# First attention of a two-layer kernel: two heads in lockstep in the 64-row halves of the array

## The chip, the cores and the metric

The kernel runs on one core of one Trainium2 chip. The metric is the device time of one execution in microseconds (us), the median of several executions. Lower is better.

## The reference

The input x is 4 sequences of 2048 tokens with 256 features. The first layer adds a gated recurrence and an attention to x, and the second layer adds a causal attention and a gated feed-forward. The change touches only the attention of the first layer:

```
dist = softmax(mean over tokens of (x @ Wr + br));  top_idx = the 4 best of 16 heads of each sequence
Qk, Kk, Vk = the queries, keys and values of those heads, each times the gate g of its head
scores = einsum('bksd,bktd->bkst', Qk, Kk) / sqrt(64)
attn = softmax(scores, axis=-1)
out = einsum('bkst,bktd->bksd', attn, Vk)        # then out @ Wo + bo
```

There are 4 sequences x 4 heads = 16 (sequence, head) pairs, called units, of 2048 queries, 2048 keys and 64 features per head. This attention has no mask, so all 2048 x 2048 scores of a unit are computed.

## The kernel before, in words

The program is a row of stages that run one after the other: recurrence, route, project0, attend0 (the first attention), between, attend1 (the second attention) and close. Each engine has its own in-order list of instructions, written by hand, and semaphores join the lists. `pipelined` writes a loop with its edges: `body(at)` is called once for each block t, and `at(2)`, `at(1)`, `at(0)` and `at(-1)` are the blocks two ahead, one ahead, current and just finished (`far`, `mid`, `cur`, `prev`). The order inside `body` is the order of the work.

In attend0 a block is 512 queries of one unit. So there are 4 blocks per unit and 64 blocks. The 2048 keys are 16 key tiles of 128 (`KT`), and `x` runs over them. A block needs:

- Maxima. `chunk` (L698) multiplies 128 queries by 512 keys with the high parts of both into one of three PSUM banks (`chunk_ps`), 16 times. VectorE reduces each bank to a maximum (`read`, L815). This is done two blocks ahead, one chunk and one read beside each key tile. VectorE takes the maximum over all keys, negated (L880). TensorE turns it into a row (L747), VectorE copies the row (L867), and SyncE writes it by DMA as one more row of the queries (L673), against a row of ones among the keys.
- Scores. For each key tile two matmuls (L736) add up high x high, high x low, low x high and the negated maximum. The 64 features of the three products, 192 rows, stand as 96 rows in `ka`/`qa` and 97 rows in `kb`/`qb`. The scores stand transposed, 128 keys x 512 queries, in one of three banks (`score_ps`). The matmuls of tile x wait until the exponential of tile x - 3 has read its bank (`before`, L734).
- Exponentials. ScalarE writes exp(scale * score) to one of 8 buffers (`probs`, `RING`, L778).
- Weighted sums. `pv` (L706) multiplies the values of a tile (128 keys x 64 features) by the exponentials in plain 32-bit floats. Even tiles go to PSUM partitions 0 to 63 and odd ones to 64 to 127 of one bank (`pv_ps`). `VALUES_AT` puts them in batches of 2, 4, 4 and 4 tiles behind key tiles 4, 8, 12 and 15, with the last two behind.
- Sums of the exponentials. GpSimd adds 11 of the 16 tiles (L801), VectorE the other 5 (L832), and VectorE adds both (L839).
- Finish. ScalarE copies `pv_ps` to `u` (L782). Beside key tiles 4 to 7 of the next block TensorE turns `u` and adds its two halves with the matrix `fold` (L722), and sums over the partitions with a column of ones (L723). VectorE divides (L843 to L848) and SyncE stores the output.

The keys, queries and values of the next unit are loaded by nine DMAs (`load`), into the other of two sides.

## Time and profile before

| | us |
|---|---|
| median of 3 runs | 4293.97 |
| lowest and highest run | 4264.47, 4295.19 |
| span of the profiled execution | 4287.0 |
| first to last score matmul of attend0 | 432.0 to 1815.8 |

The list of runs does not mark which one was profiled, so its own device time is known only by the span, from its first to its last instruction, which is 6.97 us below the median of the runs. Times in the rows further down are counted from the start of the span. The profile's first part gives the busy time of each engine. A page of it cuts the span into 40 slices of 107 us. Below it stand lines by engine and operation, and the timeline. PE is TensorE, PEld its weight loads, DVE VectorE, ACT ScalarE, POOL GpSimd and SPq SyncE's DMA queue. A 32-bit float matmul is recorded as two instructions, so `pv` of one tile is two records. The recorded duration of a matmul reaches beyond the start of the next one, so the spacing of starts, and not the duration, says how fast TensorE goes.

### The profile page before, as it was taken

The numbers are of one execution on the slowest core, as the hardware profiler recorded it, in microseconds if no ns is written. First come the engines' busy times: TensorE is split into PE (matmuls) and PEld (weight loads), VectorE is DVE, ScalarE is ACT, GpSimd is POOL, SyncE is SP. The second block draws the span as 40 slices with busy tenths as digits, with TensorE's granted clock in tenths as the row PEclk, the third lists the DMA queues.
The fourth block names the chain that finished last, engine by engine and source line by source line (L and its number), as shares of the span: only waits on it lengthen the run. The fifth ranks groups of instructions, "written<-read, shape, count | busy, mean of one in ns | idle before, by whom it ended". The sixth has DMA issues, their size and how long they took to land. (4 is left out here: it accounts for less than half of the span.)

```text
span 4287.0 us, 81390 instructions
## 1 busy us (share of the span) xinstructions
PE 3941.9 (92%) x20496; PEld 1989.4 (46%) x20496; DVE 3158.5 (74%) x6537; ACT 2368.2 (55%) x4299; POOL 1390.9 (32%) x1837
## 2 busy tenths in 40 slices
PE   7576999999999999979996999999999999999998
PEld 3265555555555555557774233333333333333326
DVE  7655787777777777647775888887878787887851
ACT  7632555555555555523331466666667676676672
POOL 1100556565666656634442111111111111111110
PEclk9887999999999999989997799999999999999999
DMA  4366211122111311045545223323322122223207
GB/s 143 104 225 233 71 41 42 42 66 52 42 42 43 75 42 41 7 140 172 169 160 128 43 45 45 45 46 45 46 37 39 32 42 40 46 46 47 46 6 239
DMA packets 304725, 323.14 MB, mean 75 GB/s; under 512 B 135162, under 2 KB 253050, under 8 KB 296058
## 3 DMA queue, kind: packets, MB, share of 16 engines
q1 hardware_dynamic: 304250, 317.57, 30.3%
q8 instruction: 206, 3.38, 0.4%
q14 instruction: 269, 2.20, 0.2%
HBM read 182.89 MB, written 125.83 MB: 72 GB/s over the span
## 5 line engine op out<-in xcount | busy, mean ns | idle before, releaser
L1483 ACT ACTIVATE attend_probs<-attend_score_ps 128x512 f32<-128x512 f32 (+3 forms) x2560 | 1203.4, 541 | 653.9 <-PE attend_score_ps L1438 645.1
L1527 DVE TENSOR_REDUCE attend_part<-attend_chunk_ps 128x1 f32<-128x512 f32 x1536 | 991.2, 682 | 88.4 <-PE attend_chunk_ps L1409 84.7
L778 ACT ACTIVATE attend_probs<-attend_score_ps,attend_scale_u 128x512 f32<-128x512 f32 x1024 | 700.9, 688 | 539.6 <-PE attend_score_ps L736 497.6
L1409 PE MATMUL attend_chunk_ps<-attend_ks,attend_qs 96*128 96x512 bf16 (+3 forms) x2560 | 915.8, 365 | 76.5 <-DMA attend_v<-v 36.4
L1438 PE MATMUL attend_score_ps<-attend_qs,attend_ks 97*128 97x512 bf16 (+3 forms) x2560 | 892.5, 356 | 46.5 <-issue 22.7
L819 DVE TENSOR_REDUCE attend_part<-attend_chunk_ps 128x1 f32<-128x512 f32 x1024 | 675.1, 683 | 296.5 <-PE attend_chunk_ps L703 296.1
L801 POOL TENSOR_TENSOR attend_sum_p<-attend_sum_p,attend_probs 128x512 f32<-128x512 f32 x576 | 761.5, 1322 | 311.6 <-ACT attend_probs L778 272.5
L1511 POOL TENSOR_SCALAR_AFFINE_SELECT attend_probs<-attend_probs 128x128 f32<-128x128 f32 x1024 | 295.7, 292 | 1591.7 <-ACT attend_probs L1483 1569.7
L1532 DVE CUSTOM_DVE_ANT_0 attend_masked_out<-attend_chunk_ps,program_upper 128x128 f32<-128x128 f32 (+3 forms) x1024 | 490.6, 486 | 233.2 <-PE attend_chunk_ps L1409 217.3
L1409 PEld LDWEIGHTS attend_chunk_ps<-attend_ks,attend_qs 96*128 96x128 bf16 x2560 | 249.9, 98 | 856.5 <-DVE attend_part L1527 409.1
L1421 PE MATMUL attend_pv_ps<-attend_probs,attend_v 128*32 128x512 f32 (+3 forms) x5120 | 610.7, 549 | 0.5 <-POOL attend_probs L1511 0.5
L711 PE MATMUL attend_pv_ps<-attend_probs,attend_v 128*64 128x512 f32 x2048 | 495.9, 605 | 0.0
L736 PE MATMUL attend_score_ps<-attend_qa,attend_ka 96*128 96x512 f32 x1024 | 452.9, 442 | 9.0 <-issue 8.8
L703 PE MATMUL attend_chunk_ps<-attend_ka,attend_qa 96*128 96x512 f32 x1024 | 418.9, 414 | 26.9 <-DMA attend_v<-v 24.5
L736 PE MATMUL attend_score_ps<-attend_qb,attend_kb 97*128 97x512 f32 x1024 | 407.9, 398 | 0.0
L1438 PEld LDWEIGHTS attend_score_ps<-attend_qs,attend_ks 97*128 97x128 bf16 x2560 | 251.1, 99 | 219.0 <-ACT attend_probs L1483 60.2
L736 PEld LDWEIGHTS attend_score_ps<-attend_qa,attend_ka 96*128 96x128 f32 x1024 | 195.7, 191 | 199.9 <-issue 167.0
L703 PEld LDWEIGHTS attend_chunk_ps<-attend_ka,attend_qa 96*128 96x128 f32 x1024 | 198.9, 195 | 100.5 <-DVE attend_part L819 32.0
L801 POOL TENSOR_TENSOR attend_sum_p<-attend_probs 128x512 f32<-128x512 f32 x64 | 81.8, 1277 | 480.5 <-ACT attend_probs L778 302.9
L711 PEld LDWEIGHTS attend_pv_ps<-attend_probs,attend_v 128*64 128x64 f32 x2048 | 124.2, 136 | 232.2 <-issue 175.1
L832 DVE TENSOR_TENSOR attend_sum_v<-attend_sum_v,attend_probs 128x512 f32<-128x512 f32 x192 | 208.8, 1088 | 14.2 <-ACT attend_probs L778 10.0
L736 PEld LDWEIGHTS attend_score_ps<-attend_qb,attend_kb 97*128 97x128 f32 x1024 | 194.9, 190 | 23.1
(200 smaller groups left out, 4101.0 us busy)
## 6 DMA issues: line engine op xcount, KB each, us to landing
parts<-between_parts SPq DMA_DIRECT2D x96, 256.0 KB, 2.5
attend_qs<-parts SPq DMA_DIRECT2D x96, 256.0 KB, 8.2
attend_ks<-parts SPq DMA_DIRECT2D x96, 256.0 KB, 18.1
qk_hi<-project_hi SPq DMA_DIRECT2D x32, 512.0 KB, 4.2
qk_lo<-project_lo SPq DMA_DIRECT2D x32, 512.0 KB, 5.4
o<-attend_out SPq DMA_DIRECT2D x128, 128.0 KB, 2.0
v<-between_vs SPq DMA_DIRECT2D x64, 256.0 KB, 3.6
attend_v<-v SPq DMA_DIRECT2D x16, 1024.0 KB, 23.9
```

Of the source, the lines that this page charges most:

```text
L703: e.matmul(chunk_ps[:, x % CBANKS], qa[:, s.side, s.q * BLOCK + j * P:s.q * BLOCK + (j + 1) * P], ka[:, s.side, kc * BLOCK:(kc + 1) * BLOC ...
L711: e.matmul(pv_ps[half, :], v[:, s.side, x], probs[:, x % RING], start=(x < 2), stop=(x >= KT - 2))\
L736: mm = e.matmul(score_ps[:, x % BANKS], k_[:, cur.side, x * P:(x + 1) * P], q_[:, cur.side, cur.q * BLOCK:(cur.q + 1) * BLOCK], start=(hal ...
L778: e.activation(probs[:, x % RING], score_ps[:, x % BANKS], ACT.Exp, scale=scale_u[:, s.side:s.side + 1]).then_inc(exp_done, 1)
L801: e.tensor_tensor(sum_p[:], a, probs[:, x % RING], ALU.add).then_inc(added_p, 1)
L819: e.tensor_reduce(part[:, x // QB, x % QB:x % QB + 1], chunk_ps[:, x % CBANKS], AX.X, ALU.max).then_inc(chunk_read, 1)
L1409: e.matmul(chunk_ps[:, n % CBANKS, 0:width], qs[0:R, s.slot, h, tile:tile + P], ks[0:R, s.slot, h, kc * BLOCK:kc * BLOCK + width], start=T ...
L1421: mm = e.matmul(pv_ps[h * HV:(h + 1) * HV, off:], v[:, s.slot, kt, h * HV:(h + 1) * HV], probs[:, (g * G1 + h) % RING, off:], start=(kt == ...
L1438: e.matmul(score_ps[:, x % BANKS, off:], ks[:, cur.slot, h, kt * P:(kt + 1) * P], qs[:, cur.slot, h, q * BLOCK + off:(q + 1) * BLOCK], sta ...
L1483: e.activation(probs[:, x % RING, off:], score_ps[:, x % BANKS, off:], ACT.Exp, scale=DH1 ** -0.5).then_inc(exp_done, 1)
L1527: e.tensor_reduce(part[:, h, j, 1 + kc:2 + kc], src, AX.X, ALU.max).then_inc(chunk_read, 1)
L1532: e.tensor_tensor_reduce(masked_out[:, n % 2, 0:width], src[:, 0:width], upper[:, BLOCK - width:], 1.0, LOWEST, ALU.add, ALU.max, part[:, ...
```

## The change

Only attend0 changes (with `fold` gone from `constants` and `program`). Two heads of a sequence now go together (`W = 2`). A block is 512 queries of both, so there are 32 blocks. The first head's 64 features stand in partitions 0 to 63 and the second head's in 64 to 127 of `q_hi`, `q_lo`, `k_hi` and `k_lo`.

- A key tile has eight score matmuls of 64 rows in place of four of 96 or 97: three products and one of a row of ones against the negated maximum (`unit_row`, `minus`), each for head 0 and then head 1. The two heads write to different banks.
- `BANKS` is still 3, but a key tile now takes two of them. The matmuls of tile x wait for both (`bank_before`).
- A chunk is two matmuls, one for each head, into one of two items of two banks each (`item_ps`), and one VectorE instruction reads both. The turned maxima and the finish use the same two items in turn.
- The weighted sums write the two heads to the two halves of `pv_ps`, 8 tiles at a time: tiles 0 to 7 behind key tile 9 of the block, and tiles 8 to 15 behind key tile 1 of the next (`VALUES_AT`).
- `RING` is 16 buffers of two heads. `sum_v` and `sum_p` have two slots each.
- GpSimd adds 12 of 16 tiles and VectorE 4, for each head by itself.
- The finish is eight matmuls with the ones and four transposes, all behind key tile 9 of the next block.
- A pair of heads is loaded by five DMAs of 128 partitions.

```
-    RING = 8
-    BANKS, CBANKS = 3, 3
+    RING, BANKS = 16, 3
+    by_vector = [x for x in range(KT) if x % 4 == 3]
+    by_pool = [x for x in range(KT) if x % 4 != 3]
+    VALUES_AT = {1: (-1, 8, 16), 9: (0, 0, 8)}
+    PEAK_AT, FINISH_AT = 1, 9
...
+        N = W * KT
+        def bank_before(x):
+            return x - BANKS if x >= BANKS else max(y for y in range(N) if y % BANKS == x) - N
...
+            def score(s, x):
+                for n, (k_, q_) in enumerate(((k_hi, q_hi), (k_hi, q_lo), (k_lo, q_hi), (unit_row, minus))):
+                    for w in range(W):
+                        y = x * W + w
+                        rows = slice(w * HALF, (w + 1) * HALF)
+                        if n == 0 and w == 0:
+                            wait(e, exp_done, s.t * N + max(bank_before(x * W + i) for i in range(W)) + 1)
...
+                        mm = e.matmul(score_ps[:, y % BANKS], lhs, rhs, start=(n == 0), stop=(n == 3))
+                        if n == 3:
+                            mm.then_inc(scores_ready, 1)
+            def chunk(s, x, number, slot):
...
+                wait(e, item_read, number - 1)
+                for w in range(W):
+                    rows = slice(w * HALF, (w + 1) * HALF)
+                    mm = e.matmul(item_ps[:, slot, w], q_hi[rows, s.side, s.q * BLOCK + j * P:s.q * BLOCK + (j + 1) * P],
+                                  k_hi[rows, s.side, kc * BLOCK:(kc + 1) * BLOCK], start=True, stop=True)
+                mm.then_inc(item_ready, 1)
...
+                for w in range(W):
+                    mm = e.matmul(pv_ps[w * DH0:(w + 1) * DH0, :], v[:, s.side, x, w * DH0:(w + 1) * DH0],
+                                  probs[:, x % RING, w], start=(x == 0), stop=(x == KT - 1))
...
+            def finish(s, number, slot):
...
+                for w in range(W):
+                    for j in range(S):
+                        e.matmul(item_ps[:, slot, 1, w * S + j:w * S + j + 1], sums[:, w, j * P:(j + 1) * P], ones[:],
+                                 start=True, stop=True)
+                for j in range(S):
+                    mm = e.transpose(item_ps[:, slot, 0, j * P:(j + 1) * P], u[:, j * P:(j + 1) * P], ident)
...
+                for x in range(KT):
+                    if cur is not None:
+                        score(cur, x)
+                    items = list(items_at(at, x))
+                    for kind, number, slot in items:
+                        if kind == "chunk":
+                            chunk(far, x, number, slot)
+                    if x in VALUES_AT:
+                        d, lo, hi = VALUES_AT[x]
+                        if at(d) is not None:
+                            for y in range(lo, hi):
+                                pv(at(d), y)
+                    for kind, number, slot in items:
+                        if kind == "peak":
+                            turn_peak(mid, number, slot)
+                        if kind == "finish":
+                            finish(prev, number, slot)
...
+            def read(s, x, number, slot):
...
+                e.tensor_reduce(part[:, :, x // QB, x % QB], item_ps[:, slot], AX.X, ALU.max).then_inc(item_read, 1)
```

ScalarE waits for `pv_done` and the additions of the tile 16 back, does the exponentials of head 0 and head 1 of a tile one after the other, and copies `u` behind the exponentials of key tile 1 of the next block.

The order of TensorE's instructions in the steady part of attend0, before. `attend_qa`, `attend_ka`, `attend_qb` and `attend_kb` are the two packed halves of the scores, and the words in brackets name the semaphores that are waited for:

```order
L736 MATMUL attend_score_ps<-attend_qa,attend_ka 128x512 [waits attend0_exp_done]
L736 MATMUL attend_score_ps<-attend_qb,attend_kb 128x512
L72 ISA
L703 MATMUL attend_chunk_ps<-attend_ka,attend_qa 128x512 [waits attend0_chunk_read]
L709 ISA
L711 MATMUL attend_pv_ps<-attend_probs,attend_v 64x512 [waits attend0_exp_done]
L709 ISA
L711 MATMUL attend_pv_ps<-attend_probs,attend_v 64x512 [waits attend0_exp_done]
```

The same engine now, from key tile 1 to key tile 2 (`x2` are the two heads). Of the sixteen `pv` rows of the batch three stand:

```order
L741 MATMUL attend_score_ps<-attend_q_hi,attend_k_hi 128x512 [waits attend0_exp_done]
L741 MATMUL attend_score_ps<-attend_q_hi,attend_k_hi 128x512
L741 MATMUL attend_score_ps<-attend_q_lo,attend_k_hi 128x512 x2
L741 MATMUL attend_score_ps<-attend_q_hi,attend_k_lo 128x512 x2
L741 MATMUL attend_score_ps<-attend_minus,attend_unit_row 128x512 x2
L752 MATMUL attend_item_ps<-attend_k_hi,attend_q_hi 128x512 [waits attend0_item_read]
L752 MATMUL attend_item_ps<-attend_k_hi,attend_q_hi 128x512
L766 MATMUL attend_pv_ps<-attend_probs,attend_v 64x512 [waits attend0_exp_done]
L766 MATMUL attend_pv_ps<-attend_probs,attend_v 64x512
L766 MATMUL attend_pv_ps<-attend_probs,attend_v 64x512 [waits attend0_exp_done]
...
L759 MATMUL attend_item_ps<-program_ident,attend_peak 8x128 [waits attend0_item_read,attend0_peaked]
L741 MATMUL attend_score_ps<-attend_q_hi,attend_k_hi 128x512 [waits attend0_exp_done]
```

Where two score matmuls and one chunk stood between two waits for the exponentials, eight and two stand now, and the turned maxima come behind a whole batch of weighted sums.

The order of VectorE's instructions at the start of a block, before (`attend_part` takes the maxima, `attend_row` is the turned row, `attend_sums` the total):

```order
L819 TENSOR_REDUCE attend_part<-attend_chunk_ps 128x1 [waits attend0_peaked,attend0_chunk_ready]
L819 TENSOR_REDUCE attend_part<-attend_chunk_ps 128x1 [waits attend0_chunk_ready]
L839 TENSOR_TENSOR attend_sums<-attend_sum_v,attend_sum_p 128x512 [waits attend0_folded,attend0_added_v,attend0_added_p]
L819 TENSOR_REDUCE attend_part<-attend_chunk_ps 128x1 [waits attend0_chunk_ready]
L867 CAST attend_row<-attend_fold_ps 4x128 [waits attend0_row_in1,attend0_peak_turned]
L819 TENSOR_REDUCE attend_part<-attend_chunk_ps 128x1 [waits attend0_chunk_ready] x6
```

And now:

```order
L869 TENSOR_REDUCE attend_part<-attend_item_ps 128x2 [waits attend0_peaked,attend0_item_ready]
L869 TENSOR_REDUCE attend_part<-attend_item_ps 128x2 [waits attend0_item_ready]
L922 CAST attend_row<-attend_item_ps 8x128 [waits attend0_row_in1,attend0_item_ready]
L883 TENSOR_TENSOR attend_sum_v<-attend_sum_v,attend_probs 128x512 [waits attend0_added_v,attend0_exp_done] x2
L869 TENSOR_REDUCE attend_part<-attend_item_ps 128x2 [waits attend0_item_ready] x2
L892 TENSOR_TENSOR attend_sums<-attend_sum_v,attend_sum_p 128x512 [waits attend0_item_ready,attend0_added_v,attend0_added_p]
L892 TENSOR_TENSOR attend_sums<-attend_sum_v,attend_sum_p 128x512
```

The copy of the row now stands ahead of the additions and of the total, behind a transpose that TensorE reaches after the batch.

## Rows read from the trace of the kernel before

**Rows 1.** The page: busy time of each engine, 40 slices

```profile
PE 3941.9 (92%) x20496; PEld 1989.4 (46%) x20496; DVE 3158.5 (74%) x6537; ACT 2368.2 (55%) x4299; POOL 1390.9 (32%) x1837
...
PE   7576999999999999979996999999999999999998
...
PEclk9887999999999999989997799999999999999999
```

**Rows 2.** Windows of attend0; PE, PEld, DVE, ACT, POOL busy us, then TensorE's granted clock

```profile
432.00:1816.00 1384.00, 1373.70 (x6148) 795.13 (x6146) 1060.95 (x1657) 737.37 (x1086) 840.07 (x638) 1.00 0.19 46
```

**Rows 3.** Score matmuls, one line: duration min/median/max ns, first and last start

```profile
L736 PE MATMUL attend_score_ps<-attend_qa,attend_ka x1024: 389/472/776, 432.0 to 1815.6; 96*128 96x512 f32 x171
```

**Rows 4.** Timeline of TensorE, four key tiles, one batch, next tile

```profile
1206.56 0.50 PE L736 MATMUL attend_score_ps<-attend_qa,attend_ka 96*128 96x512 f32 x1
1206.90 0.40 PE L736 MATMUL attend_score_ps<-attend_qb,attend_kb 97*128 97x512 f32 x1
1207.14 0.40 PE L703 MATMUL attend_chunk_ps<-attend_ka,attend_qa 96*128 96x512 f32 x1
1207.37 0.40 PE L736 MATMUL attend_score_ps<-attend_qa,attend_ka 96*128 96x512 f32 x1
...
1209.24 0.39 PE L703 MATMUL attend_chunk_ps<-attend_ka,attend_qa 96*128 96x512 f32 x1
1209.56 1.94 PE L711 MATMUL attend_pv_ps<-attend_probs,attend_v 128*64 128x512 f32 x8
1211.43 0.50 PE L736 MATMUL attend_score_ps<-attend_qa,attend_ka 96*128 96x512 f32 x1
```

**Rows 5.** Groups of attend0 by line: count, busy us, mean ns, idle before

```profile
L801 POOL TENSOR_TENSOR attend_sum_p<-attend_sum_p,attend_probs 128x512 f32<-128x512 f32 x574 | 758.7, 1322 | 311.3 <-ACT attend_probs L778 272.5
L778 ACT ACTIVATE attend_probs<-attend_score_ps,attend_scale_u 128x512 f32<-128x512 f32 x1023 | 700.4, 688 | 539.6 <-PE attend_score_ps L736 497.6 <-POOL attend_sum_p L801 21.9
L819 DVE TENSOR_REDUCE attend_part<-attend_chunk_ps 128x1 f32<-128x512 f32 x994 | 656.9, 683 | 282.1 <-PE attend_chunk_ps L703 281.7
L736 PEld LDWEIGHTS attend_score_ps<-attend_qa,attend_ka 96*128 96x128 f32 x1023 | 195.4, 191 | 199.9 <-issue 167.0 <-ACT attend_probs L778 4.9
L832 DVE TENSOR_TENSOR attend_sum_v<-attend_sum_v,attend_probs 128x512 f32<-128x512 f32 x191 | 207.1, 1084 | 11.4 <-ACT attend_probs L778 7.2
L839 DVE TENSOR_TENSOR attend_sums<-attend_sum_v,attend_sum_p 128x512 f32<-128x512 f32 x63 | 43.1, 684 | 1.4 <-POOL attend_sum_p L801 1.2
L782 ACT ACTIVATE attend_u<-attend_pv_ps 128x512 f32<-128x512 f32 x63 | 37.7, 598 | 153.8 <-PE attend_pv_ps L711 153.8
L880 DVE TENSOR_REDUCE attend_peak<-attend_part 128x4 f32<-128x16 f32 x63 | 10.7, 170 | 7.3
```

**Rows 6.** Timeline of the last finish, two of its four parts

```profile
1820.77 0.41 PE L722 MATMUL attend_fold_ps<-program_fold,attend_u 128*128 128x64 f32 x2
...
1821.02 0.34 PE L723 MATMUL attend_fold_ps<-attend_ones,attend_sums 128*128 128x1 f32 x2
...
1821.22 0.41 PE L722 MATMUL attend_fold_ps<-program_fold,attend_u 128*128 128x64 f32 x2
```

**Rows 7.** Timeline beside the finish: last score matmul, chunk, exponential

```profile
1200.72 0.40 PE L736 MATMUL attend_score_ps<-attend_qb,attend_kb 97*128 97x512 f32 x1
...
1201.35 0.69 ACT L778 ACTIVATE attend_probs<-attend_score_ps,attend_scale_u 128x512 f32<-128x512 f32 x1 [1.66 <-PE attend_score_ps L736]
```

**Rows 8.** Timeline where the weight load waited for an exponential

```profile
802.53 2.42 ACT L778 ACTIVATE attend_probs<-attend_score_ps,attend_scale_u 128x512 f32<-128x512 f32 x4 [2.68 <-PE attend_score_ps L736]
...
803.27 0.19 PEld L736 LDWEIGHTS attend_score_ps<-attend_qa,attend_ka 96*128 96x128 f32 x1 [0.60 <-ACT attend_probs L778]
```

**Rows 9.** Chunk matmuls, one line: columns as in rows 3

```profile
L703 PE MATMUL attend_chunk_ps<-attend_ka,attend_qa x1024: 389/395/796, 411.8 to 1780.0; 96*128 96x512 f32 x171
```

**Rows 10.** Timeline of TensorE ahead of a fall of the clock, idle time in brackets

```profile
975.58 0.50 PE L736 MATMUL attend_score_ps<-attend_qa,attend_ka 96*128 96x512 f32 x1 [1.62 <-issue]
```

**Rows 11.** Windows, columns as in rows 2: prologue, a fall, back

```profile
415.00:430.00 15.00, 13.91 (x25) 6.70 (x24) 14.34 (x28) 0.00 (x0) 0.00 (x0) 0.50 0.18 41
978.00:980.50 2.50, 2.50 (x7) 1.98 (x6) 1.99 (x4) 1.72 (x3) 1.27 (x1) 0.50 0.00 0
985.00:988.00 3.00, 3.00 (x16) 1.69 (x16) 2.10 (x4) 1.57 (x3) 2.54 (x2) 1.00 0.02 5
```

**Rows 12.** Timeline at the lower granted clock, start of the scores

```profile
432.42 0.63 PE L736 MATMUL attend_score_ps<-attend_qb,attend_kb 97*128 97x512 f32 x1
433.15 0.69 ACT L778 ACTIVATE attend_probs<-attend_score_ps,attend_scale_u 128x512 f32<-128x512 f32 x1 [47.92 <-PE attend_score_ps L736]
...
435.13 0.34 PEld L736 LDWEIGHTS attend_score_ps<-attend_qa,attend_ka 96*128 96x128 f32 x1 [0.30 <-issue]
...
435.77 0.63 PE L736 MATMUL attend_score_ps<-attend_qb,attend_kb 97*128 97x512 f32 x1
...
436.20 0.63 PE L703 MATMUL attend_chunk_ps<-attend_ka,attend_qa 96*128 96x512 f32 x1
```

More of the change, by code:

```diff
@@ L633, in attend0 @@
[L633 to L641 removed]
+        q_hi, q_lo, k_hi, k_lo = (sb(n, [P, 2, T], F32R) for n in ("q_hi", "q_lo", "k_hi", "k_lo"))
@@ new lines, in attend0 @@
+        v = sb("v", [P, 2, KT, W * DH0])
+        gate, scale = sb("gate", [P, units * W]), sb("scale", [P, units * W])
+        gate_u, scale_u = sb("gate_u", [P, 2, W]), sb("scale_u", [P, 2, W])
+        ones, unit_row = sb("ones", [P, 1]), sb("unit_row", [P, P], F32R)
+        probs = sb("probs", [P, RING, W, BLOCK])
+        sum_v, sum_p = sb("sum_v", [P, 2, W, BLOCK]), sb("sum_p", [P, 2, W, BLOCK])
+        sums = sb("sums", [P, W, BLOCK])
+        part = sb("part", [P, W, S, QB])
+        peak, row = sb("peak", [P, W * S]), sb("row", [W * S, 2, P], F32R)
@@ L708, in pv @@
                     wait(e, u_ready, s.t)
-                e.wait_ge(exp_done, s.t * KT + x + 1)
-                half = slice(x % 2 * DH0, x % 2 * DH0 + DH0)
-                e.matmul(pv_ps[half, :], v[:, s.side, x], probs[:, x % RING], start=(x < 2), stop=(x >= KT - 2))\
-                    .then_inc(pv_done, 1)
-            def finish(s, j, rows):
-                if j == 0:
-                    e.wait_ge(u_ready, s.t + 1)
-                    e.wait_ge(summed, s.t + 1)
-                    wait(e, out_ready, s.t)
-                    e.wait_ge(row_ready, rows)
-                e.matmul(fold_ps[:, j * DH0:(j + 1) * DH0], u[:, j * P:(j + 1) * P], fold, start=True, stop=True)
-                e.matmul(fold_ps[:, S * DH0 + j:S * DH0 + j + 1], sums[:, s.slot, j * P:(j + 1) * P], ones[:],
-                         start=True, stop=True).then_inc(folded, 1)
+                e.wait_ge(exp_done, s.t * N + (x + 1) * W)
@@ L753, in body @@
-                if far is not None:
-                    for _ in range(rest):
-                        chunk(far, c)
-                        c += 1
-                if cur is not None:
-                    pv(cur, KT - 2)
-                    pv(cur, KT - 1)
+                        score(cur, x)
[3 more added lines that the diff above has]
+                            chunk(far, x, number, slot)
@@ L859, in body @@
                 for x in range(KT):
-                    if far is not None:
-                        for _ in range(beside[x]):
-                            read(far, c)
-                            c += 1
-                    if mid is not None and x == 2:
-                        e.wait_ge(peak_turned, mid.t + 1)
-                        wait(e, row_in[mid.slot], mid.turn * 16)
-                        e.tensor_copy(row[:, mid.slot], row_ps).then_inc(row_ready, 1)
-                    if cur is not None and x - 3 in by_vector:
-                        add(cur, x - 3)
+                    for kind, number, slot in items_at(at, x):
+                        if kind == "chunk":
+                            read(far, x, number, slot)
+                        if kind == "peak":
+                            e.wait_ge(item_ready, number + 1)
+                            wait(e, row_in[mid.slot], mid.turn * 16 * W)
+                            e.tensor_copy(row[:, mid.slot], item_ps[0:W * S, slot, 0, 0:P]).then_inc(item_read, 1)
+                        if kind == "finish":
+                            normalise(prev, number, slot)
@@ L870, in body @@
+                    if cur is not None and x - 2 in by_vector:
+                        add(cur, x - 2)
                     if prev is not None and x == 1:
+                        add(prev, KT - 1)
+                    if prev is not None and x == 3:
                         total(prev)
-                    if prev is not None and x == 9:
-                        normalise(prev)
                 if far is not None:
-                    for _ in range(rest):
-                        read(far, c)
-                        c += 1
@@ L878, in body @@
[L878 to L884 removed]
+                    e.wait_ge(item_read, first_item(body_of(at)) + len(present(body_of(at)) if isinstance(body_of(at), int) else ALL))
```

281 lines of the change are left out of this document (140 added, 141 removed).

## The prediction

> **What bounds the kernel now.** I read the page first [rows 1]. TensorE is busy 92% of the span, and its digits are 9 all through slices 4 to 16, which hold attend0. The window of attend0 says the same: TensorE 1373.7 of 1384 us, VectorE 1061, GpSimd 840, ScalarE 737, clock 1.00 [rows 2]. Then I took the length of a block. From the first to the last score step lie 1383.6 us and 1023 key tiles [rows 3], 1.352 us each, so a block of one head is 21.64 us and two are 43.28 us. Third, the timeline of TensorE shows the price of each piece [rows 4]. In a dense stretch matmuls of 512 columns start every 0.234 us, and a key tile (two scores, a chunk) is 0.70 us. Eight records of weighted sums take 1.87 us up to the next score, and there the first score matmul comes 0.34 us ahead of the second, 0.11 us more than in the stream. Last, who waits for whom [rows 5]: ScalarE spent 497.6 us waiting for scores, and TensorE's weight loads spent 4.9 us waiting for exponentials. So TensorE is the bound, and three banks for single tiles hide ScalarE wholly. The reader should keep that last pair of numbers in mind, because the change alters what the three banks cover.
>
> **The change: what TensorE issues.** I count for one new block, 512 queries of two heads, against 43.28 us. It is assumed at first that the 64-row matmuls of the two heads run side by side, a pair in one spacing of 0.234 us. No row shows this form, since all score and chunk matmuls have 96 or 97 rows. Its price lies between one spacing and two for a pair. The weighted sums show that halves can overlap, though they are halves by columns: a record has 512 columns and lasts about 0.6 us, yet records start every 0.21 us. I take one spacing, and keep two as a rival. The scores of two heads are then four spacings per key tile, as before, and only the chunks halve, from two spacings to one: 16 x 0.234 = 3.7 us less. The weighted sums have the same 32 records, at (1.87 - 0.11) / 8 = 0.22 us each 7.0 us per batch of eight tiles. Before, two blocks have ten batches and now one has two, which saves 8 changes of some 0.2 to 0.35 us, about 2 us. The finish costs 0.45 us per part before (1821.22 - 1820.77), eight parts in two blocks, of which the two matmuls with ones are 0.2 us [rows 6]. Now it is 8 x 0.2 + 4 transposes at about 0.2 (no more than the fold matmul's 0.25) = 2.4 us against 3.6. So TensorE has some 7 us less to issue. If it never waited the new block would be 36 us.
>
> **The change: the wait that comes in.** A key tile now fills two of three banks, so the matmuls of tile x + 1 wait for the first exponential of tile x, the one just being fed. One round of this is a chain, with nothing to hide it but one chunk:
> - from the first weight load to the second matmul start 0.34 us [rows 4],
> - two more spacings to the fourth product of head 0, 0.47 us,
> - from the start of that matmul to the start of its exponential 0.63 us (1200.72 to 1201.35) [rows 7],
> - the exponential 0.69 us [rows 5],
> - from its end to the next weight load 0.05 us (802.53 + 0.69 = 803.22, then 803.27) [rows 8].
>
> The sum is 2.18 us per key tile of two heads. TensorE has about 1.27 us of work in it (0.11 + 5 x 0.234) and ScalarE 1.38 us, so both wait for each other. In a block two of the sixteen rounds are covered by a batch. From key tile 15 to key tile 0 the modulo puts the second head on the bank of the last exponential (32 is not a multiple of 3), so that round waits for both: 2.18 + 0.69 = 2.87 us. The block is 13 x 2.18 + 2.87 + 2 x (1.27 + 7.1) + 0.25 for the turned maxima + 2.4 = 50.6 us, 7.32 us more than 43.28. Over 32 blocks that is 234 us. What waits behind the blocked matmul on TensorE is the next chunk, and so VectorE, but both have slack.
>
> **The other engines.** VectorE reads 16 items of 1024 columns. Between 16 columns at 170 ns and 512 at 683 ns [rows 5] lie 1.03 ns per column, so 512 more cost 0.53 us and a read 1.21 us (at most twice 0.683 = 1.37). 16 reads are 19.4 us, six additions at 1.08 are 6.5, two totals 1.4, and the rest about 2.5: 30 of 50.6 us. It stands idle in each batch, since the copy of the row and the division come behind it, and must then catch up. After the first batch the copy, two additions and two reads take about 5 us, while TensorE needs the second item 5.7 us after the batch. This holds, narrowly. GpSimd has 22 additions at 1.32 = 29 us. ScalarE has 32 x 0.69 + 0.6 = 22.6 us. A ring of 16 tiles leaves all of them a block of room, and the copy of `u` stands beside the next score. These edits I cost at nothing. If that cover went, VectorE's 30 us would show only in rounds under 1.9 us. The prologue is not covered. Two blocks of maxima, 32 reads, run ahead of the first score, 32 x 1.21 = 39 us against 20 us before (411.8 to 432.0, at one read per 0.68 us [rows 3, 5, 9]), so + 19 us. Loads move fewer bytes in all, one pair ahead, and cost nothing. The sum so far is 234 + 19 = 253 us.
>
> **The clock.** TensorE would stand still about 0.9 us in each 2.18 us. In attend0 before it hardly pauses. The one fall I looked at came right after a pause of 1.62 us [rows 10], and the clock was then 0.50 for a few us and 1.00 again after dense matmuls [rows 11]. In the prologue, where a chunk comes only every 0.68 us, it stayed at 0.50 for all of 415 to 430. So rounds with pauses can lower it to 1.2 GHz. A round there is 0.64 to the second matmul, 2 x 0.43, 0.73 to the exponential, 0.69 and 0.05 [rows 12] = 2.97 us, 0.79 more. A stretch between two batches has seven rounds, 5.5 us if all are slow, and the start of the next batch is slow too, at double price, until the clock is back, some 2.5 us. That is 0 to 8 us per stretch, 0 to 512 us over 64 stretches. The rows lie on both sides, and I take half, 250 us. If it never came back, batches and finish double too (another 6 us per stretch, 380 us).
>
> The Trainium skill (TensorE: Matmul & The Clock Gate, A second HAM failure mode: psum-queue depth-cycling) says of a kernel that cycled its PSUM banks that "the PE micro-idles between MM groups frequently enough that HAM oscillates". By that rule the whole 512 us would be paid, and the sum would be 5059 us in place of 4797. Rows 10 agree that a pause is followed by a fall, but no row has this rhythm.
>
> The Trainium skill (TensorE: Matmul & The Clock Gate, Part 3: Packing small matmuls — row/col tiling) gives a measured 3.07x for four row tiles at once, so overlap with some loss. As an estimate from that page, a set of tiles then costs at most 4 / 3.07 = 1.3 spacings in place of one. The chain has three spacings and a block 14 rounds, so the sum would be 0.21 x 14 x 32 = 94 us higher, 4891 us. No run here shows it yet.
>
> **The sum.** 4287.0 + 253 + 250 = 4790 in the profiled execution's own span. The median of the runs is 7 us above the span, so 4797 us.
>
> **The rivals.**
> - *The halves do not overlap.* Ten matmuls at 0.234 per key tile. The chain has its last product of head 0 at the seventh matmul: 0.34 + 5 x 0.234 + 0.63 + 0.69 + 0.05 = 2.88 us, with 2.44 us of it busy, so the clock holds. The block is 13 x 2.88 + 3.57 + 2 x (2.44 + 7.1) + 2.65 = 62.7 us, + 623 + 19, which ends at 4936 us. A weight load is recorded at 191 ns [rows 5] and a pair needs two of them, which speaks for a part of this. That they start 0.11 us apart at an exposed start speaks against.
> - *The wait does not bind, and TensorE's saving arrives.* Then the block is 36 us, - 233 + 19, and the clock holds: 4080 us. This needs a round below 1.65 us ((43.28 - 19.4 - 0.7) / 14, with 19.4 for batches, maxima and finish), and from there down the change is faster. The exponential, its start latency and the handover alone are 1.37 us, so three further matmul starts would have to fit in 0.28. It could only happen if the 0.63 us shrank where head 1's matmul follows at once. Little speaks for it.
> - *The clock never comes back inside the stage.* 253 + 512 + 380: 5439 us. Against it, batches are dense for 7 us, and dense work brought it back [rows 11].
>
> **How the numbers follow.** The forecast, rounds that wait, with a clock term from 0 to 512 us (4547 to 5059), gets 0.74. No overlap gets 0.14, the clock that stays down 0.04, and the faster one 0.06, with 0.02 left for an end near no change. The range of 4500 to 5060 us holds the forecast's own bounds and the first rival. A measurement tells about 1% from no change. Faster by more than 1% has 0.07, within 1% 0.02, slower 0.91.
>
> **What would show it.** In the profile after, ScalarE and TensorE's weight loads of the scores should wait for each other, each for some 0.8 us per key tile, with exponentials of a block's tiles 2.2 us apart at clock 1.00. The two heads' matmuls should start almost together, pairs 0.23 us apart. Score stretches should show a granted clock between 0.5 and 1 and batches a rise. A block should take 51 to 62 us, and the prologue some 39. I am wrong if the rounds come at under 1.7 us, if pairs come at 0.47 us, or if VectorE's reads end last.

## The result, and the profile after

The changed kernel takes 4501.98 us (median of 4 runs, 4500.74 to 4504.99) against 4294.58 us for the kernel before in the same session. It is slower by a ratio of 1.0509, 95% interval 1.0474 to 1.0545. The forecast was 4797 us, 503 us more than the median of before. The rise came, but it was 207 us, less than half of that. The measured time lies inside the stated range of 4500 to 5060 us by 2 us, and below 4547 us, which the forecast gave for a clock that never falls.

The page of the changed kernel: the span, the busy time of each engine, then TensorE and its granted clock in 40 slices, to set against [rows 1].

```profile
span 4502.9 us, 79458 instructions
...
PE 3878.6 (86%) x22128; PEld 1868.9 (42%) x22128; DVE 2948.0 (65%) x5820; ACT 2298.6 (51%) x4267; POOL 1468.5 (33%) x1898
...
PE   7586888888888888877999699999999999999998
...
PEclk9796999999999999978999799999999999999999
```

TensorE is busy 6 points less of a longer span. Its nines in attend0 have become eights. The windows of attend0 (columns as in [rows 2]) and of one fall of the clock:

```profile
448.00:2024.80 1576.80, 1294.29 (x7723) 672.36 (x7721) 835.00 (x934) 665.96 (x1053) 917.79 (x704) 0.96 0.08 27
836.70:843.50 6.80, 6.28 (x24) 3.52 (x26) 4.31 (x5) 2.57 (x5) 2.59 (x3) 0.50 0.01 2
```

The stage is 1577 us where it was 1384, and its granted clock is 0.96 where it was 1.00. The first of the score matmuls and the chunks by line, which answer to [rows 3, 9]:

```profile
L741 PE MATMUL attend_score_ps<-attend_q_hi,attend_k_hi x1024: 492/493/793, 448.0 to 2023.4; 64*128 64x512 f32 x171
...
L752 PE MATMUL attend_item_ps<-attend_k_hi,attend_q_hi x1024: 383/393/793, 411.0 to 1910.4; 64*128 64x512 f32 x171
```

From 448.0 to 2023.4 lie 511 key tiles, 3.083 us each, so a block is 49.3 us (43.28 before, 50.6 in the prediction without its clock term). The prologue from the first chunk to the first score is 37.0 us against 20.2. Thirty-two blocks at 6.0 us and 17 us make 210 of the 216 us between the spans.

The timeline shows one round, then a batch and the finish. `x2` are the two heads:

```profile
1200.04 0.50 PE L741 MATMUL attend_score_ps<-attend_q_hi,attend_k_hi 64*128 64x512 f32 x2 [0.54 <-ACT attend_probs L820]
...
1200.37 0.40 PE L741 MATMUL attend_score_ps<-attend_q_lo,attend_k_hi 64*128 64x512 f32 x2
...
1200.61 0.39 PE L741 MATMUL attend_score_ps<-attend_q_hi,attend_k_lo 64*128 64x512 f32 x2
...
1200.84 0.40 PE L741 MATMUL attend_score_ps<-attend_minus,attend_unit_row 64*128 64x512 f32 x2
...
1201.08 0.40 PE L752 MATMUL attend_item_ps<-attend_k_hi,attend_q_hi 64*128 64x512 f32 x2
1201.27 1.27 ACT L820 ACTIVATE attend_probs<-attend_score_ps,attend_scale_u 128x512 f32<-128x512 f32 x2 [0.71 <-PE attend_score_ps L741]
...
1202.01 0.19 PEld L741 LDWEIGHTS attend_score_ps<-attend_q_hi,attend_k_hi 64*128 64x128 f32 x2 [0.98 <-ACT attend_probs L820]
...
1203.38 7.09 PE L766 MATMUL attend_pv_ps<-attend_probs,attend_v 128*64 128x512 f32 x32
...
1210.39 1.83 PE L777 MATMUL attend_item_ps<-attend_ones,attend_sums 128*128 128x1 f32 x15
...
1212.77 0.49 PE L741 MATMUL attend_score_ps<-attend_q_hi,attend_k_hi 64*128 64x512 f32 x2
```

The pairs start 0.23 us apart, so the halves overlap. TensorE and ScalarE wait for each other in each round, as predicted. The round is 1.97 us (1200.04 to 1202.01). It was predicted at 2.18, and the missing 0.2 us stands between 1200.84 and 1201.27: the exponential starts 0.43 us after the start of its last matmul, where [rows 7] had 0.63. The batch took 7.0 us and the finish, up to the next score at 1212.77, 2.4 us, as predicted. VectorE's read of 1024 columns has a mean of 1.22 us.

This round stands in the loop, which holds blocks 9 to 24 of the 32. The other sixteen are written out ahead of it and behind it (`pipelined`), and there a round is 2.04 to 2.05 us, with 0.51 us from matmul to exponential. The last rows are of that part. They show one such round, then TensorE around the fall of the clock in the window above, at the turn of a block:

```profile
832.13 0.50 PE L741 MATMUL attend_score_ps<-attend_q_hi,attend_k_hi 64*128 64x512 f32 x2 [0.63 <-ACT attend_probs L820]
...
832.92 0.39 PE L741 MATMUL attend_score_ps<-attend_minus,attend_unit_row 64*128 64x512 f32 x2
...
833.43 1.27 ACT L820 ACTIVATE attend_probs<-attend_score_ps,attend_scale_u 128x512 f32<-128x512 f32 x2 [0.78 <-PE attend_score_ps L741]
...
834.17 0.50 PE L741 MATMUL attend_score_ps<-attend_q_hi,attend_k_hi 64*128 64x512 f32 x2 [0.62 <-ACT attend_probs L820]
...
836.79 0.80 PE L741 MATMUL attend_score_ps<-attend_q_hi,attend_k_hi 64*128 64x512 f32 x2 [1.21 <-ACT attend_probs L820]
...
850.05 0.50 PE L741 MATMUL attend_score_ps<-attend_q_hi,attend_k_hi 64*128 64x512 f32 x2
```

The round that waits for both exponentials is 2.62 us, with TensorE idle for 1.21 us at its end, and the matmul behind it is already slow. In the last two blocks there is no chunk any more to multiply, so TensorE is idle for 0.86 us of a round, and there the clock fell between two batches:

```profile
1935.25 0.49 PE L741 MATMUL attend_score_ps<-attend_q_hi,attend_k_hi 64*128 64x512 f32 x2 [0.86 <-ACT attend_probs L820]
...
1937.71 0.79 PE L741 MATMUL attend_score_ps<-attend_q_hi,attend_k_hi 64*128 64x512 f32 x2 [0.85 <-ACT attend_probs L820]
```

### The profile page after: what moved, and what is told of

The parts are those of the page before. It is cut to its first block and busy times, and to the rows that moved or that the text cites. A ratio compares the mean times of both kernels' runs of the same rounds, so it can differ in the third digit from the quotient of the medians.

```text
span 4502.9 us, 79458 instructions
## 1 busy us (share of the span) xinstructions
PE 3878.6 (86%) x22128; PEld 1868.9 (42%) x22128; DVE 2948.0 (65%) x5820; ACT 2298.6 (51%) x4267; POOL 1468.5 (33%) x1898
## 5 line engine op out<-in xcount | busy, mean ns | idle before, releaser
L1576 DVE TENSOR_REDUCE attend_part<-attend_chunk_ps 128x1 f32<-128x512 f32 x1536 | 991.8, 682 | 90.1 <-PE attend_chunk_ps L1458 86.9
L820 ACT ACTIVATE attend_probs<-attend_score_ps,attend_scale_u 128x512 f32<-128x512 f32 x1024 | 648.7, 684 | 778.7 <-PE attend_score_ps L741 753.7
L846 POOL TENSOR_TENSOR attend_sum_p<-attend_sum_p,attend_probs 128x512 f32<-128x512 f32 x640 | 838.9, 1345 | 563.1 <-ACT attend_probs L820 563.1
L869 DVE TENSOR_REDUCE attend_part<-attend_item_ps 128x2 f32<-128x1024 f32 x512 | 618.6, 1221 | 237.4 <-PE attend_item_ps L752 236.6
L741 PE MATMUL attend_score_ps<-attend_q_hi,attend_k_hi 64*128 64x512 f32 x1024 | 266.5, 517 | 282.5 <-ACT attend_probs L820 279.9
L741 PEld LDWEIGHTS attend_score_ps<-attend_q_hi,attend_k_hi 64*128 64x128 f32 x1024 | 99.4, 191 | 495.2 <-ACT attend_probs L820 481.7
L752 PE MATMUL attend_item_ps<-attend_k_hi,attend_q_hi 64*128 64x512 f32 x1024 | 220.7, 428 | 35.9 <-DMA attend_v<-v 24.6
L741 PE MATMUL attend_score_ps<-attend_q_lo,attend_k_hi 64*128 64x512 f32 x1024 | 212.3, 411 | 0.0
L741 PE MATMUL attend_score_ps<-attend_q_hi,attend_k_lo 64*128 64x512 f32 x1024 | 212.3, 411 | 0.0
L741 PE MATMUL attend_score_ps<-attend_minus,attend_unit_row 64*128 64x512 f32 x1024 | 211.8, 410 | 0.0
```

Source lines behind the costliest of these rows:

```text
L741: mm = e.matmul(score_ps[:, y % BANKS], lhs, rhs, start=(n == 0), stop=(n == 3))
L820: e.activation(probs[:, x % RING, w], score_ps[:, (x * W + w) % BANKS], ACT.Exp, scale=scale_u[:, s.side, w:w + 1]).then_inc(exp_done, 1)
L846: e.tensor_tensor(sum_p[:, s.slot, w], a, probs[:, x % RING, w], ALU.add).then_inc(added_p, 1)
L869: e.tensor_reduce(part[:, :, x // QB, x % QB], item_ps[:, slot], AX.X, ALU.max).then_inc(item_read, 1)
L1576: e.tensor_reduce(part[:, h, j, 1 + kc:2 + kc], src, AX.X, ALU.max).then_inc(chunk_read, 1)
```

## The experiments

Each of the twelve is compared with the kernel before, run beside it on the same chip (medians of 4280 to 4290 us). Eleven start from the changed kernel and one from the kernel before. The theory is the handover: with three banks and pairs, the matmuls of the next tile wait for the exponential that was just fed.

**One tile of weighted sums behind every key tile.**

```
-    VALUES_AT = {1: (-1, 8, 16), 9: (0, 0, 8)}
+    VALUES_AT = {0: (-1, 14, 15), 1: (-1, 15, 16)}
+    VALUES_AT.update({x: (0, x - 2, x - 1) for x in range(2, KT)})
```

> The changed kernel with the weighted sums one tile at a time behind every key tile, in place of two batches of eight. Handover theory (each uncovered round of 1.97 us holds 0.7 us in which TensorE waits for the exponential that frees the bank): the sums fill the waits, a round becomes 1.27 + 0.86 + 0.3 for the change of shape = 2.4 us, a block 16 x 2.4 + 2.2 = 40.6 us against 49.0, about 4235 us. Rival (TensorE's own work and its changes between 64-row and 64-column shapes bound it): 14 more changes of some 0.45 us per block, about 4700 us.

It took 4226.5 us, 0.9855 of before (0.9816 to 0.9893). Of the versions with two heads this is the only one clearly faster than the kernel before, by 1.4%. A round on its timeline, with the next one's start:

```profile
1100.80 0.50 PE L742 MATMUL attend_score_ps<-attend_q_hi,attend_k_hi 64*128 64x512 f32 x2
...
1101.83 0.40 PE L753 MATMUL attend_item_ps<-attend_k_hi,attend_q_hi 64*128 64x512 f32 x2
1102.03 1.26 ACT L821 ACTIVATE attend_probs<-attend_score_ps,attend_scale_u 128x512 f32<-128x512 f32 x2 [1.28 <-PE attend_score_ps L742]
...
1102.15 1.08 PE L767 MATMUL attend_pv_ps<-attend_probs,attend_v 128*64 128x512 f32 x4
...
1103.16 0.50 PE L742 MATMUL attend_score_ps<-attend_q_hi,attend_k_hi 64*128 64x512 f32 x2
```

The exponential of head 0 ends at 1102.72, while TensorE is still in the weighted sums, so TensorE does not wait for it: 2.36 us a round. The rival, that changes of shape cost too much, is out. A change costs about 0.15 us here (1.01 us from 1102.15 to the next score, for 0.86 of streaming). The clock in attend0 is 0.99 in this run: 20 us at the lower level, 138 us in the changed kernel. I estimate from the lengths of the blocks that some 40 of the 275 us gained come from that.

**Two tiles behind every second key tile**, with `{1: (-1, 14, 16)}` and `(0, x - 3, x - 1)` for x = 3, 5, ... 15.

> The same in batches of two behind every second key tile. Handover theory: eight rounds covered at 1.27 + 1.7 + 0.45 = 3.4 us, eight uncovered at 1.97, + 2.2 + 0.6 = 46 us per block, about 4405 us. Rival: six more changes of shape per block, about 4590 us.

It took 4342.9 us, 1.011 of before (1.0067 to 1.0154): faster than expected, since the changes of shape were priced too high and the clock fell less (20 us at the lower level), but on the right side of the rival. By the first and last score its block is 44.6 us. With 2, 8 and 16 batches per block the blocks are 49.3, 44.6 and 40.6 us. Each further batch covers one more wait.

**ScalarE's waits in the order of before.**

```
-                            wait(e, sem_, old * n + (max(tiles.index(back), 1) - 1) * W + w + 1)
                             e.wait_ge(scores_ready, s.t * N + x * W + w + 1)
+                            wait(e, sem_, old * n + (max(tiles.index(back), 1) - 1) * W + w + 1)
```

> The changed kernel with ScalarE waiting for the scores first and for the additions behind them, as the kernel before does. Handover theory, and the guess that this order explains why an exponential starts 0.43 us after the start of the last matmul here and 0.63 us before: rounds of 2.17 us, 14 x 32 x 0.2 = 90 us more, about 4592 us. If TensorE's own work bounds the rounds: unchanged, 4502 us. If the extra pause is what brings the clock down, rows show a granted clock of 0.5 in score stretches, and 100 to 400 us more on top.

It took 4508.6 us (1.0518 of before, 1.0474 to 1.0562), 7 us more than the changed kernel's 4502 and inside their intervals. The time alone says nothing for the theory, and the expected 90 us did not come. The trace says more. The matmul and its exponential:

```profile
1101.73 0.40 PE L741 MATMUL attend_score_ps<-attend_minus,attend_unit_row 64*128 64x512 f32 x2
...
1102.26 1.27 ACT L820 ACTIVATE attend_probs<-attend_score_ps,attend_scale_u 128x512 f32<-128x512 f32 x2 [0.81 <-PE attend_score_ps L741]
```

The start lies 0.53 us behind, 0.10 more than in the loop of the changed kernel, and the round is 2.06 us for 1.97. One wait now stands behind the wait for the scores, and before it was two. My expectation of 0.2 us counted both. In the sixteen blocks written out the same edit took the rounds from 2.04 to 2.02 us, so there the extra wait cost nothing. By the rounds that is some 20 us in all, and 7 were measured. That the clock would fall more often did not happen (125 us at the lower level).

**The kernel before with the wait for the scores last.**

```
                 for x in range(KT):
-                    e.wait_ge(scores_ready, s.t * KT + x + 1)
...
                     wait(e, sem_, old * n + additions(tiles, back))
+                    e.wait_ge(scores_ready, s.t * KT + x + 1)
```

> The kernel before with ScalarE's wait for the scores behind its two other waits, the order of the changed kernel. An exponential should start 0.43 us after the start of its matmul in place of 0.63. TensorE never waits for it there, so no difference: 4290 us within 0.5%.

It took 4272.6 us, 0.9993 of before (0.9971 to 1.0015). In the loop the exponentials that waited for scores start 0.43 us behind the start of the matmul in place of 0.63, one of them here with the chunk that follows the matmul by 0.23 us:

```profile
1219.69 0.39 PE L703 MATMUL attend_chunk_ps<-attend_ka,attend_qa 96*128 96x512 f32 x1
...
1219.89 0.69 ACT L777 ACTIVATE attend_probs<-attend_score_ps,attend_scale_u 128x512 f32<-128x512 f32 x1 [0.45 <-PE attend_score_ps L736]
```

So in the loop 0, 1 and 2 waits behind the one that ends last give 0.43, 0.53 and 0.63 us. The records of the kernel before show what stands between: the wait for the scores ends on a register instruction of ScalarE at 1201.15, a second one follows at 1201.25, and the exponential at 1201.35. In the loop the value that a wait compares with depends on the loop's counter. Outside it, where the values are constants, the order is the other way round: 0 waits give 0.51 us (this run and the changed kernel), 1 gives 0.48 (the run above) and 2 give 0.43 (the kernel before). Why, no run shows. With three banks for single tiles it costs nothing. In a handover chain inside the loop it is paid each round.

**The four score matmuls of head 0 ahead of those of head 1** (the loops over n and w exchanged).

> The changed kernel with the four score matmuls of head 0 ahead of the four of head 1, in place of the heads in turn. If two matmuls in different row halves run side by side only where they are neighbours, seven or eight spacings remain of eight: rounds of 1.97 to 2.1 us and covered rounds 0.9 us longer, 4560 to 4620 us. If nothing overlaps any more: rounds of 2.45 us, about 4790 us. If the halves do not overlap in either order (the rival of the prediction): unchanged, 4502 us.

It took 4505.7 us (1.0498, 1.046 to 1.0537), no change. That is what the rival "no overlap in either order" expected, and it is not what happened. The timeline shows both heads' first matmuls within one group, and the round is as short as before:

```profile
1100.93 0.51 PE L741 MATMUL attend_score_ps<-attend_q_hi,attend_k_hi 64*128 64x512 f32 x2 [0.51 <-ACT attend_probs L820]
...
1101.27 0.41 PE L741 MATMUL attend_score_ps<-attend_q_lo,attend_k_hi 64*128 64x512 f32 x2
...
1102.89 0.51 PE L741 MATMUL attend_score_ps<-attend_q_hi,attend_k_hi 64*128 64x512 f32 x2 [0.52 <-ACT attend_probs L820]
```

Head 1's first matmul started beside head 0's first, ahead of three of head 0's that come before it in the program. The run could not tell overlap from none by its time, so the next one takes the overlap away.

**Both heads in the same half** (`rows = slice(0, HALF)` in `score` and `chunk`, so that head 1's own scores are left out).

> The changed kernel with the score and chunk matmuls of both heads reading partitions 0 to 63, so that both use the same half of the array (head 1's scores are then not computed). If the halves really run side by side in the changed kernel, that is lost here: the chain gets three more spacings of 0.234 us, rounds of 2.68 us, covered rounds 1.17 us longer, (14 x 0.71 + 2 x 1.17) x 32 = 393 us more, about 4895 us. If they never overlapped: unchanged, 4502 us.

It took 5439.7 us (1.27, 1.2649 to 1.2751). Head 0's and head 1's matmuls now alternate:

```profile
1533.23 0.73 PE L741 MATMUL attend_score_ps<-attend_q_hi,attend_k_hi 64*128 64x512 f32 x2
1533.80 0.62 PE L741 MATMUL attend_score_ps<-attend_q_lo,attend_k_hi 64*128 64x512 f32 x2
...
1535.89 0.49 PE L741 MATMUL attend_score_ps<-attend_q_hi,attend_k_hi 64*128 64x512 f32 x1
```

A round there is 2.66 us (expected 2.68), so the halves do overlap in the changed kernel, and 0.7 us per round is what the overlap saves. The other 545 us over the expected 4895 go with the clock:

```profile
1523.00:1546.00 23.00, 22.59 (x105) 14.26 (x102) 10.74 (x13) 6.52 (x11) 9.71 (x7) 1.00 0.04 12
1500.00:1522.00 22.00, 22.00 (x52) 15.04 (x53) 6.13 (x5) 6.33 (x10) 11.01 (x9) 0.50 0.00 0
900.00:1500.00 600.00, 590.42 (x1897) 365.64 (x1894) 210.81 (x239) 160.60 (x254) 214.31 (x168) 0.72 0.06 22
```

TensorE is recorded busy for 590 of 600 us, and its granted clock is 0.72 on average. It alternates between 1.00 and 0.50, with 7 to 34 us at the lower level each time, 1499 us in all. A long pause is thus not needed for a fall. The kernel before, with 96 and 97 rows and TensorE recorded as busy for 1374 of 1384 us [rows 2], had 1.00. What about the work in one half brings the clock down was not separated.

**The exponential of head 0 done twice**, the second waiting for the first.

> The changed kernel with every exponential of head 0 done twice (the second waits for the first), so that TensorE's pause in a round is longer. Handover theory: the chain grows by 0.69 us and a wait of 0.1 to 0.2 us, rounds of 2.8 us, 14 x 0.85 x 32 = 380 us more, about 4880 us, if the clock holds. If longer pauses lower the clock in all stretches, as the prediction's clock term supposed of the shorter ones: a granted clock of 0.5 between the batches, rounds of 3.6 us, 5100 to 5400 us. If TensorE's own work bounds the rounds: some 4520 us.

It took 5154.3 us (1.2037, 1.1994 to 1.208). The windows, one stretch at each level:

```profile
1511.00:1524.00 13.00, 9.76 (x57) 4.21 (x53) 5.79 (x8) 5.39 (x9) 3.17 (x3) 1.00 0.00 0
1525.00:1544.00 19.00, 14.74 (x58) 7.94 (x58) 6.13 (x5) 9.82 (x16) 11.19 (x10) 0.50 0.00 1
900.00:1500.00 600.00, 455.29 (x2102) 237.27 (x2102) 231.07 (x261) 271.64 (x420) 244.84 (x190) 0.70 0.06 22
```

Two score starts in the first of them:

```profile
1519.16 0.50 PE L742 MATMUL attend_score_ps<-attend_q_hi,attend_k_hi 64*128 64x512 f32 x2 [1.26 <-ACT attend_probs L825]
...
1521.84 0.50 PE L742 MATMUL attend_score_ps<-attend_q_hi,attend_k_hi 64*128 64x512 f32 x2 [1.26 <-ACT attend_probs L825]
```

Rounds at the higher clock are 2.68 us, which the handover theory put at 2.8. With TensorE idle for 1.26 us in each (0.54 in the changed kernel, 0.63 outside its loop), the clock falls in every stretch between batches (1366 us at the lower level), and the time lies where the fallen clock was expected, some 270 us over the 4880 of a clock that holds. The clock term of my prediction was about the price of this kernel, not of the one I predicted.

**Four score banks.** The item ring shrinks to three banks, and VectorE reads each head by itself.

```
-    RING, BANKS = 16, 3
+    RING, BANKS = 16, 4
...
-                    mm = e.matmul(item_ps[:, slot, w], ...
+                    mm = e.matmul(item_ps[:, (slot + w) % 3], ...
...
-                e.tensor_reduce(part[:, :, x // QB, x % QB], item_ps[:, slot], AX.X, ALU.max).then_inc(item_read, 1)
+                for w in range(W):
+                    e.tensor_reduce(part[:, w, x // QB, x % QB:x % QB + 1], item_ps[:, (slot + w) % 3], AX.X, ALU.max).then_inc(item_read, 1)
```

> The changed kernel with four score banks and three item banks (an item of two heads takes two of the three, and VectorE reads each head by itself, 2 x 0.68 us in place of 1.22), batches of eight as they are. Handover theory: the wait for the exponential just fed is gone. What is late next is TensorE at 1.2 us a round or VectorE at 1.37 us. If VectorE, which stands idle behind both batches: 32 us of its own work + 13 us = 45 us per block, about 4375 us. If TensorE: 36 us per block, about 4090 us. Rival (the bank is not what the rounds wait for): rounds stay at 1.97 us, about 4510 us.

It took 4376.8 us, 1.0208 of before (1.0172 to 1.0245), as expected if VectorE comes next. TensorE's timeline, a chunk that waited and the next two score starts:

```profile
1103.85 0.50 PE L753 MATMUL attend_item_ps<-attend_k_hi,attend_q_hi 64*128 64x512 f32 x2 [2.29 <-DVE attend_part L871]
1104.19 0.39 PE L742 MATMUL attend_score_ps<-attend_q_hi,attend_k_hi 64*128 64x512 f32 x2
...
1105.47 0.40 PE L742 MATMUL attend_score_ps<-attend_q_hi,attend_k_hi 64*128 64x512 f32 x2
```

Where TensorE does not wait for VectorE a round is 1.28 us, so the bank was what the rounds of the changed kernel waited for. VectorE's timeline shows the new bound:

```profile
1103.12 7.72 DVE L871 TENSOR_REDUCE attend_part<-attend_item_ps 128x1 f32<-128x512 f32 x12
1119.06 0.21 DVE L899 RECIPROCAL attend_inv<-attend_item_ps 128x8 f32<-128x8 f32 x1 [8.22 <-PE attend_item_ps L781]
```

It stands idle for 8.2 us behind a batch, and then TensorE waits for its reads.

**Four banks, batches of four, turned maxima and finish ahead of the batch.**

> As the run with four score banks, with batches of four tiles behind key tiles 1, 5, 9 and 13, and the turned maxima and the finish ahead of the batch instead of behind it, so that VectorE works through it. Handover theory: nobody waits long, and TensorE's own work is left, 16 x 1.2 + 4 x (3.4 + 0.45) + 2.2 = 36.8 us per block, about 4110 us. If VectorE bounds it at 33 to 38 us per block with its stalls: 4110 to 4150 us. Rival (64-row and 64-column shapes in turn cost more than 0.45 us per change): over 4230 us.

It took 4362.9 us (1.0181, 1.0143 to 1.0219), 250 us above what I expected of it. VectorE idles through each batch of weighted sums for want of a chunk, and TensorE then waits for it. The last two rows are for the 600 us from 900 on: us in total, times, longest:

```profile
1120.08 2.58 DVE L871 TENSOR_REDUCE attend_part<-attend_item_ps 128x1 f32<-128x512 f32 x4 [4.86 <-PE attend_item_ps L753]
...
PEld attend_item_ps L753 <- DVE attend_part L871: 81.9, 155, 3.0
...
PE attend_item_ps L753 <- DVE attend_part L871: 37.0, 20, 2.6
```

**The changed kernel with only the turned maxima and the finish ahead.**

> The changed kernel with the turned maxima and the finish ahead of the batches on TensorE, so that VectorE does not stand idle behind them. Handover theory: VectorE is not on the path with three score banks, rounds stay at 1.97 us, 4502 us within 0.5%. Rival (VectorE, late after a batch, holds the rounds up): 2 to 5 us less per block, 4340 to 4440 us.

It took 4520.7 us (1.0555, 1.051 to 1.06), 19 us or 0.4% above the changed kernel. Its rounds stayed at 1.96 to 1.98 us in the loop, so VectorE was not what they waited for.

**Four banks with batches of two, and with one tile each**, both with the maxima and the finish ahead.

> Four score banks and three item banks, with batches of two tiles behind every second key tile and the turned maxima and the finish ahead of a batch. Batches of four left VectorE idle in a batch and late behind it. If even flow is what was lacking: rounds of 1.29 and 3.2 us, 8 x 4.5 + 2.4 = 38.4 us per block, about 4155 us, less than the 4227 us of a batch behind every tile. If VectorE's two reads of 0.68 us and its additions hold TensorE up even so: 41 us or more per block, 4240 us or more.

> Four score banks and three item banks, with one tile of weighted sums behind every key tile, and the turned maxima and the finish ahead of it. If the sums behind every tile already cover the wait for the bank, the fourth bank gives nothing: rounds stay at 2.36 us, and what is left is the price of VectorE's two reads, 4225 to 4250 us. If the wait still costs something there (the profile with three banks shows weight loads waiting 0.8 us for exponentials, which may only be the other side of the weighted sums' own time), rounds fall towards 2.2 us: about 4150 us.

They took 4270.1 us (0.9981, 0.9963 to 0.9999) and 4342.0 us (1.0148, 1.0131 to 1.0165). The first was expected at 4155 if even flow was all that was lacking, so that guess fell. Its time and its block of 41.4 us lie where I had put them for VectorE's reads and additions holding TensorE up. Most of its pairs of rounds are 4.5 us, but the two with the maxima and with the turn of the block are 1.3 and 0.8 us longer, and the one with the finish is 3.2 us longer, where the finish itself is 2.4. In the second the plain rounds stay at 2.36 us, so a fourth bank gives nothing once every wait is covered, but the time is 100 us over the expected one. Part of that is the clock, at the lower level for 116 us (20 us with three banks), and part is waits, where the finish was moved ahead:

```profile
1107.49 1.29 DVE L872 TENSOR_REDUCE attend_part<-attend_item_ps 128x1 f32<-128x512 f32 x2 [1.07 <-PE attend_item_ps L754]
1108.24 0.94 PE L779 MATMUL attend_item_ps<-attend_ones,attend_sums 128*128 128x1 f32 x7 [0.79 <-DVE attend_part L872]
```

The finish wants its banks right after a chunk was written to them, and TensorE stands until VectorE has read it. Behind the weighted sums, as in the changed kernel, that read is covered. Whether four banks with the finish left behind would beat three was not run.

## Why the prediction was right or wrong

- **What bounds the kernel before**: TensorE, with ScalarE hidden by three banks. The wait that comes in was named rightly and seen in the timeline. The runs that filled the wait (4226.5 us) and that removed it (rounds of 1.28 us) show it.
- **What TensorE issues**: the overlap of the halves, taken at one spacing for a pair, is what the trace has. The same-half run put the other price at 2.66 us a round. Batches, finish and VectorE's read came out as worked out. The rival without overlap is out. The estimate from the Trainium skill (TensorE: Matmul & The Clock Gate, Part 3: Packing small matmuls — row/col tiling), at most 1.3 spacings for a set, is not reached: here a pair costs 1.0.
- **The round, 2.18 us**: mis-sized. It was 1.97 us in the loop and 2.04 to 2.05 outside it. The 0.63 us from matmul to exponential in [rows 7] was taken in the loop and held two waits of ScalarE that stand behind the wait for the scores in the kernel before and ahead of it now. It is 0.43 us now in the loop and 0.51 outside. I read the latency as one of the chip, where the list of instructions would have shown that part of it belonged to an order that the change altered. At some 0.17 us over 14 rounds and 32 blocks that is about 76 us too much.
- **The prologue**, + 19 us: 17.
- **The clock, 250 us**: the step that failed. The prediction charged half of what it would cost if the clock fell in every stretch of rounds between two batches. The granted clock of attend0 is 0.96. The clock records of the trace show 22 stretches at 0.50, of 3 to 20 us each, 138 of 1575 us. Twelve of them start at the turn of a block, behind the round that waits for both exponentials (TensorE idle for 1.21 us above), five in the first round behind a finish, one in a batch and one stands at the first scores. Only three fall in the middle of plain rounds, all in the last two blocks. Plain rounds with pauses of 0.54 to 0.63 us kept the clock at 1.00 till the next turn or finish. Those with 0.86 us, in the last two blocks, lost it, and those with 1.26 us, in the run with the doubled exponential, lost it in every stretch.

  A fall at a turn costs 2.6 us: the stretch above took 13.3 us from 836.79 to 850.05, against 2.05 + 8.58 for a round and a covered one elsewhere. Added up against the same rounds of other blocks, all of them cost about 50 us, 17 of it in the last two blocks. I had put half of the full price because the rows lay on both sides. That half was a guess.

The turn of a block was 2.54 to 2.62 us and not 2.87, another 9 us too much. Together 253 + 250 becomes 253 - 76 - 9 + 50, about 218 us, beside 216 measured. Of the rule on cycling PSUM banks that the prediction quoted from the Trainium skill (TensorE: Matmul & The Clock Gate, A second HAM failure mode: psum-queue depth-cycling), this kernel shows little (0.96) and the run with the doubled exponential much more (0.70).

## What to carry to other kernels

Count banks in units of what is fed at once: three banks hide the reader of single tiles, and with pairs the producer waits for the very reader that it just fed. If no bank is free, fill that wait with other work of the producer, in pieces as long as the wait, one per round. Before taking a start latency from another kernel, look at which waits stand behind the one that ends last, and whether it was taken inside a loop.

## What the hardware showed that I had not expected

- Inside the loop each further wait of ScalarE behind the one that ends last costs 0.10 us: 0.43, 0.53 and 0.63 us from matmul start to exponential. Outside it the same three orders give 0.51, 0.48 and 0.43 us.
- A matmul in one row half can start ahead of earlier ones in the other half. With head 0's four ahead of head 1's four, head 1's first started beside head 0's first. Within one half they started in the order of the program.
- With all score and chunk matmuls in one 64-row half, and TensorE recorded as busy for 590 of 600 us, the granted clock was 0.72.
- Two exponentials in a row start 0.58 us apart though each is recorded at 0.69 us, so the round that waits for both is 0.58 us longer (2.62 after 2.04), not 0.69.
